# The second attention of a two-layer kernel with 64-column value strips, three score portions and no loop

## The edit

The second attention gets a function of its own, `second_attention`, built like the first one; `attention_stage` and its helpers go. The two value parts lie side by side in a strip, 32 columns high part and 32 columns low part of a head, and each of the two probability parts is multiplied with both at once, over a pair of heads; the "rows" job comes once for each pair and adds the two halves while it copies them out. A head's scores are written in three portions over two banks: tile 3, tiles 2 and 0 together, tile 1. The jobs alternate between two `pj` banks. The copies of the transposed probabilities come in two parts. All 64 steps are written out.

```diff
-        s_ps = ps(st, n_("s_ps"), [P, 3 * SEQ])
-        pj = ps(st, n_("pj"), [P, SEQ])
+        s_ps = ps(st, "s_ps_l1", [P, 2, SEQ])
+        pj = ps(st, "pj_l1", [P, 2, SEQ])
...
# TensorE, before: the value product of one head, and one step
-                for k in range(RT):
-                    o = o_ps[:, k * P:SEQ]
-                    c = slice(T_AT[k], T_AT[k] + T_WIDTH[k])
-                    for n, (a, b) in enumerate(((vh, pth), (vh, ptl), (vl, pth))):
-                        last = eng.matmul(o, a[:, k, j * P:(j + 1) * P], b[:, m % 2, c],
...
# TensorE, after
+            def values(m, ks):
+                g, j = divmod(m, HPG)
+                pair, jj = divmod(j, 2)
+                for k in ks:
+                    c = slice(T_AT[k], T_AT[k] + T_WIDTH[k])
+                    for part in (pth, ptl):
+                        last = eng.matmul(o_ps[:, k * P:SEQ], strip[:, g % 2, k, pair, 64 * jj:64 * jj + P], part[:, m % 2, c],
+                                          start=(jj == 0 and k == 0 and part is pth), stop=(jj == 1 and k == 2 and part is ptl))
+                return last
...
+            def scores(s, tiles):
+                if s:
+                    eng.wait_ge(exp_done, RT * s + {3: -1, 2: 0, 1: 1}[tiles[0]])
...
+            for s in range(LAST):
+                if s < NH:
...
+                    scores(s, (3,))
+                    scores(s, (2, 0))
+                job_at(s, "A")
+                m = s - 1
+                if 0 <= m < NH:
+                    eng.wait_ge(exp_done, RT * m + RT)
+                    if m:
+                        eng.wait_ge(tl_done, 2 * m - 1)
+                    transposes(m, (0,))
+                job_at(s, "B")
+                m = s - 2
+                if 0 <= m < NH:
...
+                    eng.wait_ge(tl_done, 2 * m + 1)
+                    values(m, (0,))
+                if s < NH:
+                    scores(s, (1,))
+                m = s - 1
+                if 0 <= m < NH:
+                    if m:
+                        eng.wait_ge(tl_done, 2 * m)
+                    transposes(m, (1, 3, 2))
+                m = s - 2
+                if 0 <= m < NH:
+                    eng.wait_ge(tl_done, 2 * m + 2)
+                    values(m, (1, 3, 2)).then_inc(pv_done, 1)
+                job_at(s, "C")
+                job_at(s, "D")
...
# where the jobs stand (step, place)
+        for g in range(GROUPS):
+            if g:
+                SLOT[(4 * g - 4, "C")] = ("q", g, 0)
+                SLOT[(4 * g - 3, "C")] = ("k", g, 0)
+            SLOT[(4 * g + 4, "B")] = ("rows", 2 * g, 0)
+            SLOT[(4 * g + 6, "B")] = ("rows", 2 * g + 1, 0)
+            SLOT[(4 * g + 7, "A")] = ("back", g, 0)
+        for b in range(BATCH):
+            end_ = 16 * b + 19
+            last_ = b == BATCH - 1
+            for t, at in enumerate(((end_, "C"), (end_ + 1, "A"), (end_ + 1, "C") if last_ else (end_ + 2, "A"),
+                                    (end_ + 2, "A") if last_ else (end_ + 3, "A"))):
+                SLOT[at] = ("out", b, t)
+            if b:
+                for t, at in enumerate(((-4, "A"), (-3, "A"), (-2, "C"), (-1, "A"))):
+                    spot = (16 * b + at[0], at[1])
+                    SLOT[spot if spot not in SLOT else (spot[0], "D")] = ("v", b, t)
...
# ScalarE, one step
+                if s < NH:
...
+                    exponent(s, 3)
+                    exponent(s, 2)
+                    exponent(s, 0)
+                job_at(s - 1, "C")
+                job_at(s, "A")
+                if 0 <= s - 1 < NH:
+                    t_hi(s - 1, 0)
+                if s < NH:
+                    exponent(s, 1)
+                if 0 <= s - 1 < NH:
+                    t_hi(s - 1, 1)
...
# VectorE, one step
+                if s < NH:
+                    maximum(s, 3)
+                    maximum(s, 2)
+                    maximum(s, 0)
+                job_at(s - 1, "C")
+                job_at(s - 1, "D")
+                if 0 <= s - 2 < NH:
+                    t_lo(s - 2, 1)
+                job_at(s, "A")
+                if s < NH:
+                    maximum(s, 1)
+                if 0 <= s - 1 < NH:
+                    t_lo(s - 1, 0)
+                job_at(s, "B")
...
-    stages.append(attention_stage("l1", W1, None, BATCH * 4, 4, 4, False, xt1_d, r1_d, out_rows))
+    stages.append(second_attention(W1))
```

More of the change, by code:

```diff
@@ L1768, in mlp_stage @@
         return dict(sp=sp, pool=pool, act=act, dve=dve, pe=pe)
[L1772 to L1785, removed]
-        st = ExitStack()
[L1787 to L1824, removed]
-        s_ps = ps(st, n_("s_ps"), [P, 3 * SEQ])
-        t_ps = ps(st, n_("t_ps"), [P, 3 * SEQ])
-        o_ps = ps(st, n_("o_ps"), [P, SEQ])
-        pj = ps(st, n_("pj"), [P, SEQ])
-        st.close()
[L1830 to L1872, removed]
-        number = {}
[L1875 to L1922, removed]
-            return {0: (), 1: (1,), 2: (0, 1), 3: (0, 1, 3)}.get(n, (0, 1, 2) + (3,) * n)
-        def lead(s):
-            return sum(slot_ == 0 for slot_ in slots_of(s))
-        def pe_jobs(eng, todo, at):
-            for job in todo:
-                what, g, t = job
-                u = number[job]
-                b = g // per_batch
-                if u:
-                    eng.wait_ge(pj_free, at.jobs(u))
-                if what in ("q", "qA") and g % per_batch == 0:
-                    eng.wait_ge(xt_in[b % XB], at.batches(32 * (b // XB + 1), 32 // XB))
-                x_h, x_l = xth[:, b % XB], xtl[:, b % XB]
-                if what == "sign":
-                    m, n = divmod(g, HM)
-                    eng.wait_ge(sign_step, 3 * SLABS * (m + 1))
-                    for c in range(KC):
-                        last = eng.transpose(pj[:].bitcast(BF16)[:, c * P:(c + 1) * P], sign_block(g, c), ident_b[:])
-                    last.then_inc(pj_done, 1)
-                    continue
-                if what == "table":
-                    eng.wait_ge(table_in, 16)
-                    eng.transpose(pj[:, 0:SC], table[:], ident[0:SC, 0:SC]).then_inc(pj_done, 1)
-                    continue
@@ new lines, in build, with second_attention, bank, made @@
+    out_rows = out.rearrange("b t d -> (b t) d")
+    def second_attention(W):
+        NH = BATCH * D // HD
+        GROUPS = NH // HPG
+        PER = GROUPS // BATCH
+        SCALE = HD ** -0.5
+        st = ExitStack()
+        xt = [sb(st, f"x2t_{s}", [P, KC, SEQ], F32R) for s in ("hi", "lo")]
+        vf = sb(st, "v2_rows", [P, RT, D])
+        strip = sb(st, "v2_strip", [P, 2, RT, 2, 192], F32R)
+        plain = {w: sb(st, w + "2_hi_lo", [P, 2, SEQ], F32R) for w in "qk"}
+        stack = {w: sb(st, w + "2_stack", [3 * HD, 2, HPG, SEQ], F32R) for w in "qk"}
+        moved = {w: dram(w + "2_moved", (GROUPS, P, 2, SEQ)) for w in "qk"}
+        STACK = dict(q=(0, 0, 1), k=(0, 1, 0))
+        pr = sb(st, "p_l1", [P, 2, TRI])
+        pth = sb(st, "pt_hi_l1", [P, 2, TRI], F32R)
+        ptl = sb(st, "pt_lo_l1", [P, 2, TRI], F32R)
+        nmax = sb(st, "nmax_l1", [P, 2, RT])
+        rsum = sb(st, "rsum_l1", [P, 2, RT, HPG])
+        rinv = sb(st, "rinv_l1", [P, 2, RT, 2])
+        oraw = sb(st, "o_raw_l1", [P, SEQ])
+        on = sb(st, "o_rows_l1", [P, RT, P])
+        oth = sb(st, "ot_hi_l1", [P, PER, SEQ], F32R)
+        otl = sb(st, "ot_lo_l1", [P, PER, SEQ], F32R)
+        res = sb(st, "res_l1", [P, 2, D])
+        s_ps = ps(st, "s_ps_l1", [P, 2, SEQ])
+        t_ps = ps(st, "t_ps_l1", [P, 3 * SEQ])
+        o_ps = ps(st, "o_ps_l1", [P, SEQ])
+        pj = ps(st, "pj_l1", [P, 2, SEQ])
+        st.close()
+        s_done, max_done, exp_done, t_done, th_done, tl_done, pv_done = (
+            sem(n + "1") for n in ("s_done", "max_done", "exp_done", "t_done", "th_done", "tl_done", "pv_done"))
+        oraw_done, rinv_done, summed, oh_done, vh_done, vl_done, qh_done, strip_zero = (
+            sem(n + "1") for n in ("oraw_done", "rinv_done", "summed", "oh_done", "vh_done", "vl_done", "qh_done", "strip_zero"))
+        pj_done, pj_free = sem("pj_done1"), [sem(f"pj_free1_{q}") for q in range(2)]
+        moved_out, stack_in = ({w: sem(f"{n}_{w}1") for w in "qk"} for n in ("moved_out", "stack_in"))
+        xt_in = sem("x2t_in")
+        res_in, stored = [sem(f"res_in1_{q}") for q in range(2)], [sem(f"stored1_{q}") for q in range(2)]
+        LEAD = [("q", 0, 0), ("k", 0, 0)] + [("v", 0, t) for t in range(RT)]
+        LAST = NH + 6
+        SLOT = {}
+        for g in range(GROUPS):
[15 more added lines that the diff above has]
+                    SLOT[spot if spot not in SLOT else (spot[0], "D")] = ("v", b, t)
+        number = {}
+        for job in LEAD:
+            number[job] = len(number)
+        for s in range(LAST):
+            for place in "ABCD":
+                if (s, place) in SLOT:
+                    number[SLOT[(s, place)]] = len(number)
+        def bank(job):
+            return pj[:, number[job] % 2]
```

(230 more changed lines are left out.)

366 lines of the change are left out of this document (37 added, 329 removed).

## The computation

```
qkv = x @ w_qkv                                # x: 4 x 512 x 512, 16 heads of 32
q, k, v = ...reshape(b, s, 3, 16, 32)
scores = einsum('bqhd,bkhd->bhqk', q / sqrt(32), k)
attn = softmax(where(causal_mask, scores, NEG))
out = einsum('bhqk,bkhd->bqhd', attn, v).reshape(b, s, 512)
return out @ w_out                             # added to the residual r1_d
```

## Baseline

| what | value |
|---|---|
| time, median of 3 (lowest to highest) | 1659.49 us (1659.31 to 1660.24) |
| profiled execution: own time / span | 1654.48 us / 1652.5 us |
| granted TensorE clock, mean | 0.966 of full speed |
| PE, PEld | 1505.2 us (91%), 1318.1 us (80%) |
| DVE, ACT, POOL | 956.0 us (58%), 767.9 us (46%), 321.1 us (19%) |

### Profiler output for the unedited kernel

One profiled execution on the slowest core, in us unless ns is written; L12 is line 12 of the kernel. 1 busy time (PEld: TensorE's weight loads), 2 busy tenths in 40 slices (PEclk: granted clock), 3 DMA queues, 4 the chain that ended last, 5 costly groups with the idle time before them and its releaser, 6 DMA issues.

```text
span 1652.5 us, 26201 instructions
## 1 busy us (share of the span) xinstructions
PE 1505.2 (91%) x9492; PEld 1318.1 (80%) x9492; DVE 956.0 (58%) x1299; ACT 767.9 (46%) x1300; POOL 321.1 (19%) x341
## 2 busy tenths in 40 slices
PE   4789899799999999999999588996989999999986
PEld 4667699699999999999999476774778878878875
DVE  6677455457666666666665455632655555555562
ACT  3366445344434444444443445451665454464452
POOL 7605311375334451010000211201000000000000
PEclk9979899899999999999999799998999989999999
DMA  6835389575767666666563434433443443443421
GB/s 211 244 87 167 111 276 327 181 264 197 237 221 244 228 206 219 212 228 206 200 218 126 135 134 177 178 128 102 128 139 89 130 130 94 133 135 90 132 64 39
DMA packets 169012, 279.58 MB, mean 169 GB/s; under 512 B 10737, under 2 KB 94193, under 8 KB 166898
## 3 DMA queue, kind: packets, MB, share of 16 engines
q1 hardware_dynamic: 153954, 235.19, 44.3%
q0 software_dynamic: 9552, 33.04, 5.9%
q10 hardware_dynamic: 5440, 10.49, 1.6%
HBM read 218.38 MB, written 60.29 MB: 169 GB/s over the span
## 4 chain that ended last, share of the span: by engine, by line
PE 65%; DVE 12%; ACT 9%; DMA 8%; issue 5%; SPq 1%; POOL 0%; ACTq 0%; DVEq 0%; POOLq 0%
PE up L1442 24%; PE y_ps L1459 12%; PE pj_l L1993 10%; PE o_ps_l L2045 4%; ACT p_l L2113 3%; DMA x<-r_d 3%; PE t_ps_l L2029 2%; PE mlp_ps L1753 2%; DVE w_lo L1371 2%; ACT pt_hi_l L2121 2%; DVE pt_lo_l L2209 2%; PE hid_ps L1737 2%; PE pj_l L989 2%; DMA w_raw<-in_L_ffn_w 1%; ACT w_hi L1315 1%
## 5 line engine op out<-in xcount | busy, mean ns | idle before, releaser
L1442 PE MATMUL up<-xs_hi,w_hi 128*128 128x256 f32 x1280 | 359.6, 281 | 7.8 <-DVE w_lo L1371 5.1
L1442 PE MATMUL up<-xs_lo,w_hi 128*128 128x256 f32 x1280 | 358.6, 280 | 0.0
L1442 PE MATMUL up<-xs_hi,w_lo 128*128 128x256 f32 x1280 | 358.3, 280 | 0.0
L1371 DVE TENSOR_TENSOR w_lo<-w_raw,w_hi 128x3072 fp32r<-128x3072 f32 x80 | 271.7, 3396 | 116.7 <-ACT w_hi L1315 115.8
L1442 PEld LDWEIGHTS up<-xs_hi,w_hi 128*128 128x128 f32 x1280 | 242.1, 189 | 14.8 <-DVE w_lo L1371 7.9
L1442 PEld LDWEIGHTS up<-xs_lo,w_hi 128*128 128x128 f32 x1280 | 241.9, 189 | 2.8
L1442 PEld LDWEIGHTS up<-xs_hi,w_lo 128*128 128x128 f32 x1280 | 242.0, 189 | 0.0
L1315 ACT CAST w_hi<-w_raw 128x3072 fp32r<-128x3072 f32 x80 | 221.6, 2770 | 24.7 <-ACT y_rows L1346 12.9
L2113 ACT ACTIVATE p_l<-s_ps_l,nmax_l 128x512 f32<-128x512 f32 (+3 forms) x256 | 131.4, 525 | 143.7 <-DVE nmax_l L2201 143.7
L2209 DVE TENSOR_TENSOR pt_lo_l<-t_ps_l,pt_hi_l 128x1280 fp32r<-128x1280 f32 x64 | 95.5, 1492 | 129.4 <-ACT pt_hi_l L2121 129.4
L1336 ACT ACTIVATE silu<-up 128x512 f32<-128x512 f32 x80 | 48.0, 601 | 218.9 <-PE up L1442 218.9
(11 more groups left out here) (304 smaller groups left out, 3037.1 us busy)
## 6 DMA issues: line engine op xcount, KB each, us to landing
w_raw<-in_L_ffn_w SPq DMA_DIRECT2D x240, 512.0 KB, 5.2
q_stack_l<-q_moved_l SPq DMA_DIRECT2D x48, 256.0 KB, 4.5
k_stack_l<-k_moved_l SPq DMA_DIRECT2D x48, 256.0 KB, 4.2
y_d<-y_rows ACTq DMA_DIRECT2D x20, 512.0 KB, 3.4
q_moved_l<-q_hi_lo_l SPq DMA_DIRECT2D x16, 512.0 KB, 2.6
k_moved_l<-k_hi_lo_l SPq DMA_DIRECT2D x16, 512.0 KB, 3.3
xin<-in_L_attn_x SPq DMA_DIRECT2D x4, 1024.0 KB, 6.5
xn_d<-xin SPq DMA_DIRECT2D x4, 1024.0 KB, 4.7
```

What stands on the lines that cost most here:

```text
L1371: eng.tensor_tensor(wlo[s][:], raw[:, r, :], whi[s][:].bitcast(F32), ALU.subtract).then_inc(wlo_done, 1)
L1442: last = eng.matmul(up_ps[q][n][:, j * SLOTS:(j + 1) * SLOTS], w[s][:, at], v[:, k, :], start=(step == 0), stop=(step == 3 * KC - 1))
```

## Expected

TensorE was taken as the bound, except in steps without a projection. TensorE work 30 us, plus 4 for the job bank, minus 8 stall, plus 1, gave about 27 us less: 1632 us, between 1614 and 1646 us 8 times in 10.

## On the chip

The kernel now needs 3.6% more time.

| | before | changed kernel |
|---|---|---|
| time, median | 1659.87 us | 1719.77 us (1714.37 to 1724.21) |
| ratio, 95% interval | | 1.0359 (1.0326 to 1.0392) |
| span of the profiled execution | 1652.5 us | 1712.3 us |
| first exponential of the second attention | 1154.2 us | 1154.1 us |
| last exponential | 1618.3 us | 1683.0 us |

The second attention starts at the same moment as before, and the whole difference arises in it: its exponentials spread over 529 us, where the earlier trace rows has 464 us. From the tail behind the last one the kernel even gets back 5 us (29.3 us against 34.2 us, span less last start).

The account below looks back on a forecast made before the run.

Parts of the forecast that it names:

- On TensorE the value product loses a third: Value matmuls of each head: eight instead of twelve take 1.24 us instead of 1.86 us, 40 us less in all.
- The extra "rows" jobs: Added TensorE work in the second attention: 16 more jobs of four transposes at 0.64 us each, 10 us.
- The second bank for the jobs: Behind the last output products it saves waits of about 0.7 us each, 2 us, and about as much in the lead-in.
- TensorE sets the time where there is a projection, so its work comes off the time: Second attention: TensorE bounds steps with a projection, so 30 us of its work goes; steps without gain little.
- The score portion for tile 1 waits for the exponential of tile 3, some 8 us: Score portions: 0.3 us of TensorE stall in the half of the steps with no job there, some 8 us given back.
- the sum: Whole kernel: 30 + 4 - 8 + 1, about 27 us less.
- The strongest other way: Second attention: the order's own latency, 6.2 us a head, plus 0.5 us stall everywhere lose all gain: 1664 us; slower 0.04.

## Afterwards

### Why the prediction was wrong

**Main cause.** The changed kernel took 1719.8 us, 60 us more than before, because its TensorE waits for VectorE to make the second low part of the previous head's transposed probabilities (what is left of them after rounding to the high part; it frees the bank that the next transposes write). VectorE's new program puts that instruction behind the next head's maxima and, where q or k has just been projected, behind the low split of q or k, which waits for ScalarE in its turn. The trace shows 60.9 us of that wait, in 47 places, against 16.2 us before; 20 waits of 2.53 us, all at a low split, make up 51 us. With that one VectorE instruction moved ahead of the split, the kernel took 1674.4 us (45 us less); with TensorE's projections moved from the end of the step to behind the next scores, where they cover the wait, 1657.4 us (62 us less). The second cause is the transfer of the next batch's input: its wait rose from 1.8 to 12.5 us, and with the v projections one step later on top of the last variant the kernel took 1641.7 us (15.7 us less).

**"On TensorE the value product loses a third": right.** Forecast were 1.24 us a head; the chain has 0.81 us for six of the eight matmuls and 0.47 us for the two others, 1.28 us, against 1.86 us before. The extra "rows" jobs (four transposes that turn a pair of heads over) cost 0.44 us each at full clock, a third less than the 0.64 us assumed. The second bank for the jobs was put at 4 us; the waits of jobs for the bank and its copies fell by 14 us (19.5 to 5.5 us), though no run tested the bank by itself.

**"TensorE sets the time where there is a projection, so its work comes off the time": the step that failed.** It was true of the kernel before, where a step with a projection took 6.8 us of nearly gapless TensorE work. It was carried over to a kernel with another order on VectorE and ScalarE, without following the new order round one step. In the changed kernel a step behind a projection of q or k, with the next projection at its own end, took 9.36 us at full clock: 4.7 us on TensorE and 4.6 us on the two others, in one ring (scores, maximum, three exponentials, high split, low split, low part, transposes, values, projection, next scores). Following it needs only the durations before and the diff: maximum 0.69, three exponentials, high split 0.60, low split 0.69, low part about 0.9 us (1.49 us for all 1280 columns, of which it has 768), then transposes and values, and only behind them the projection. This was foreseeable. The Trainium skill says in "PSUM — Partial Sum Buffer", section "Engine vs sequencer instructions", that the queues of ScalarE and VectorE are strict FIFO; the trace agrees: the low part began 6.2 us after its input was there, and VectorE idled for 2.6 us of that behind a maximum that could not run.

**"The score portion for tile 1 waits for the exponential of tile 3, some 8 us": the mechanism is right, the size depends.** The changed kernel shows 8.4 us on the exponentials (and 8.7 us of unattributed wait at the scores). Once the larger wait was taken away by making the low part in its own step, the first rose to 28 us, and the kernel still took 1673.2 us. A wait that is hidden behind a longer one can't be sized from the longer one's trace.

**The transfer of the next batch's input was not in the sum.** The diff moves the first use of it to the first place of step 12 of a batch, which came 4.5 us after the transfer was issued, and the transfer takes 8.2 us. It was worth 15.7 us when the first use went one step later, in the kernel with the projections moved.

**The strongest other way** was named: the late projection at the end of each step adds 0.5 us of stall everywhere, and the first attention, with this order, ran at 6.2 us a head without projections. It was given 1664 us, and "slower" as a whole a chance of 0.04. The place was right; the stall was 2.53 us in 20 steps and 0.8 us or less in the others. The row with 6.2 us a head could have been taken as a warning about the order; what sets it in the first attention was not looked into.

**The clock follows on the waits, and it has a price.** The stage ran at a granted clock of 0.90 of 2.4 GHz against 0.97, with stretches at the lower level of 1.2 GHz behind waits (twelve matmuls in 4.84 us behind a transfer, otherwise 2.73 us). The Trainium skill, "TensorE: Matmul & The Clock Gate", section "HAM oscillation — how this bites in real kernels", describes this pattern of a wait and then a slow start; the trace agrees. With the low part moved ahead of the split and nothing else the clock was 0.95. Two steps of the changed kernel with the same ring and the same wait of 2.53 us tell the price (TensorE: busy time, granted clock, DMA share, GB/s):

```profile
1411.84:1422.78 10.94, 8.41 (x43) 0.84 0.57 150
```

```profile
1552.65:1562.01 9.36, 6.83 (x43) 1.00 0.56 149
```

Where the clock fell behind the wait the step took 1.6 us more. Zero matmuls put into the wait brought the clock of the stage back to 0.96, and the kernel took 1729.9 us, 10 us more than without them, though 40 us of zero matmuls now stood on the chain of waits itself, in steps without a long wait. So this says nothing against a price of the clock; but a clock kept up by extra work gained nothing in sum, and removing the wait gained 45 us.

With the projections moved and v one step later the kernel took 1641.7 us, 18 us under the kernel before. That is most of the 27 us forecast, but not all: 22 us of the wait on the low parts and some 24 us of waits at the scores are left. That they account for the missing 10 us is argued, not shown. Taking the low part first in the projections-moved variant moved the wait and did not shorten the time (1660.9 us).

### What to carry to other kernels

- Where one engine sets the time and the others merely keep up, a change of the others' order can make them the limit. Before work taken off the busy engine is counted as time, follow the new program round one step and write down the ring: every wait, with what stands ahead of the awaited instruction in its own engine's order.
- A job's copies must not stand in an engine's queue ahead of what the next matmuls wait for. Put long jobs of the busy engine between the request and the wait (here 62 us), or the awaited instruction ahead of the copies (here 45 us). The two gains do not add up: with both the kernel took 1660.9 us.
- When a job moves earlier, look for the transfer that feeds it.

### What the runs showed of the hardware that was not expected

- TensorE's clock fell after gaps as short as 2.53 us, but not after each of them. Of the 20 waits of this length in the changed kernel 16 were followed by 3 us at a granted clock of 0.50 to 0.73, and four by 3 us at 1.00. One of each kind (TensorE: busy time, granted clock, DMA share, GB/s):

```profile
1416.78:1419.78 3.00, 3.00 (x13) 0.50 0.43 176
```

```profile
1557.60:1560.60 3.00, 3.00 (x19) 1.00 0.46 169
```

- The wait for a transfer cost more than its length: 12.3 us of wait removed gave 15.7 us. That the clock behind the waits is the reason is argued from its rise from 0.96 to 0.98.
